# Attention and feed-forward over 192 features: products of 96 + 96 rows recut as 128 + 64, with the rests in pairs

**Trace summary.** The page is one execution under the profiler, slowest core; times in us unless marked ns, Lnnn a source line. Parts: engine busy times, 40 slices in busy tenths (PEclk is TensorE's granted clock), DMA queues, the critical chain, the costliest instruction groups (busy, mean ns, idle before and its releaser), DMA issues.

```text
span 123.1 us, 3440 instructions
## 1 busy us (share of the span) xinstructions
PE 118.6 (96%) x1178; PEld 79.8 (65%) x1178; DVE 69.8 (57%) x273; ACT 60.3 (49%) x192; POOL 40.8 (33%) x100
## 2 busy tenths in 40 slices
PE   6999999999999999999999999998999999999992
PEld 2264856765675554687658446996545998875891
DVE  2498787576686779775998812659421453100311
ACT  2211403992668769885799524856227026155000
POOL 6351273000003944955597624783000003000000
PEclk9999999999999999999999999999999999999999
DMA  3999998016557770387210000000000000000011
GB/s 97 213 240 231 223 319 242 15 48 179 162 150 221 209 153 0 103 235 201 62 34 0 5 0 5 0 3 0 5 0 5 0 3 0 5 32 0 8 43 61
DMA packets 8192, 10.80 MB, mean 88 GB/s; under 512 B 1408, under 2 KB 6880, under 8 KB 8176
## 3 DMA queue, kind: packets, MB, share of 16 engines
q1 hardware_dynamic: 7552, 9.89, 30.7%
q10 hardware_dynamic: 336, 0.34, 1.7%
q0 software_dynamic: 288, 0.36, 1.2%
HBM read 4.84 MB, written 0.44 MB: 43 GB/s over the span
## 4 chain that ended last, share of the span: by engine, by line
PE 94%; DVE 3%; ACT 1%; issue 1%
PE psum L802 13%; PE psum L914 10%; PE psum L942 10%; PE psum L816 9%; PE psum L865 8%; PE psum L952 7%; PE psum L881 7%; PE psum L925 7%; PE psum L738 6%; PE psum L852 5%; PE psum L907 2%; PE psum L793 2%; PE psum L840 2%; PE psum L874 2%; PE psum L768 1%; PE psum L931 1%
## 5 line engine op out<-in xcount | busy, mean ns | idle before, releaser
L474 ACT ACTIVATE att<-att,nmax 128x288 f32<-128x288 f32 x36 | 19.2, 536 | 0.8 <-DVE nmax L663 0.7
L456 POOL TENSOR_SCALAR att<-att,rsum 128x256 f32<-128x256 f32 (+1 forms) x36 | 17.4, 485 | 0.4 <-DVE rsum L600 0.4
L663 DVE CUSTOM_DVE_ANT_0 att<-psum,att 128x288 f32<-128x288 f32 x36 | 14.7, 453 | 3.1 <-PE psum L865 2.0
L453 POOL TENSOR_SCALAR textw<-att,rsum 128x32 f32<-128x32 f32 x32 | 9.4, 294 | 14.8 <-DVE rsum L600 14.7
L425 POOL TENSOR_TENSOR rstd<-vareps,neghalf 128x1 f32<-128x1 f32 (+2 forms) x6 | 4.5, 755 | 23.9 <-DVE vareps L569 23.9
L914 PE MATMUL psum<-attT,v 128*32 128x288 f32 x192 | 12.5, 408 | 0.0
L816 PE MATMUL psum<-wv_s,xnT 96*128 96x384 f32 (+2 forms) x32 | 12.4, 519 | 0.0
L942 PE MATMUL psum<-xnT,w_s 96*128 96x256 f32 (+1 forms) x48 | 12.2, 408 | 0.0
L942 PEld LDWEIGHTS psum<-xnT,w_s 96*128 96x128 f32 x48 | 9.0, 190 | 2.7 <-issue 0.5
L865 PE MATMUL psum<-kc,qc 64*128 64x288 f32 x64 | 10.7, 435 | 0.0
L357 POOL DMA_DIRECT2D att<-tpos x8 | 4.1, 521 | 19.3 <-ACT tpos L349 19.3
(11 more groups left out here) (112 smaller groups left out, 195.3 us busy)
## 6 DMA issues: line engine op xcount, KB each, us to landing
att<-tpos SPq DMA_DIRECT2D x32, 144.0 KB, 2.8
w_s<-in_w SPq DMA_DIRECT2D x2, 576.0 KB, 13.6
wv_s<-in_wv SPq DMA_DIRECT2D x1, 576.0 KB, 8.5
wo_s<-in_wout SPq DMA_DIRECT2D x1, 576.0 KB, 10.9
wqT_s<-in_wqT SPq DMA_DIRECT2D x1, 386.0 KB, 9.5
wq_s<-in_wq SPq DMA_DIRECT2D x1, 384.0 KB, 10.8
wk_s<-in_wk SPq DMA_DIRECT2D x1, 384.0 KB, 10.7
out_h<-xn SPq DMA_DIRECT2D x4, 96.0 KB, 1.7
```

The lines of the kernel that those rows point to most:

```text
L453: nc.gpsimd.tensor_scalar(textw[:, (b * H // 4 + grp) * 2 + t, q * NT:(q + 1) * NT], e[:, NP:N], rsum[:, g:g + 1], 1.0, ALU.mult, ALU.mult ...
L456: nc.gpsimd.tensor_scalar(e, e, rsum[:, g:g + 1], 1.0, ALU.mult, ALU.mult).then_inc(weights_done, 1)
L474: nc.scalar.activation(e, e, ACT.Exp, bias=nmax[:, g:g + 1], scale=-1.0, accum_out=esum[:, g:g + 1]).then_inc(exp_done, 1)
L663: last = nc.vector.tensor_tensor_reduce(e, bank[:, 0:N], e, -1.0, BIG, ALU.add, ALU.min, nmax[:, g:g + 1])
```

**Timings so far.**

| What | Value |
|---|---|
| time, median of 3 runs | 125.6 us (125.31 to 126.67) |
| time of the profiled execution | 124.92 us |
| its span in the profile | 123.1 us |
| granted TensorE clock, mean | 0.998 |
| VectorE busy | 69.8 us (57%), 273 instructions |
| ScalarE busy | 60.3 us (49%), 192 instructions |
| GpSimd busy | 40.8 us (33%), 100 instructions |
| VectorE busy, 40 to 60 us | 15.37 of 20 us |
| ScalarE busy, 40 to 60 us | 15.71 of 20 us |
| one product of `vt`, 96 rows x 192 columns (line 828) | mean 328 ns |
| one product of `y`, 128 rows x 192 columns (line 925) | mean 330 ns |
| `vt:1` on TensorE (line 828, 16 instructions, at 10.91 us) | 0.86 us |

**Task.**

```python
h = _L0_tok_ref(x, L0_tok_w, L0_tok_b)          # fake-quantised patches @ weights, (2, 256, 192)
h = jnp.concatenate([h, txt], axis=1)           # (2, 288, 192)
# attention on _layernorm(h): 8 heads, DK = 64, DV = 96
q = (x @ Wq) ; k = (x @ Wk) ; v = (x @ Wv)      # over 192 features
q = q / DK ** 0.5
content_logits = einsum('bhid,bhjd->bhij', q + rel_content_bias, k)
pos_k = central_mask_embed(n, F) @ Wpos
pos_logits = relative_shift(einsum('bhid,hjd->bhij', q + rel_pos_bias, pos_k))
attn = softmax(content_logits + pos_logits, axis=-1)
h = h + (einsum('bhij,bhjd->bhid', attn, v) @ Wout + bout)
# feed-forward on _layernorm(h), 192 -> 768 -> 192
h = h + gelu(x @ in_weight.T + in_bias) @ out_weight
```

**Patch.** The 192 features are cut as 128 + 64. The tokens are kept with their last 64 features twice, on partitions 0 to 63 and 64 to 127 of the second piece (the normalisation writes them a second time, and the transpose puts them there). The 64-row rests of the weights lie on the upper half (`q`, even columns of `v`, even units of `f1`) or on the lower half (`k`, the other `v` and `f1`), in new tiles `wqk_s`, `wvt_s` and `w1t_s` with loads of their own. Up to six neighbouring items of these kinds form a run: ahead of the first, TensorE does the rests of all of them, upper and lower in turn, and then each item its product of 128 rows. ORDER is new as a whole. The bias row is gone: the folded bias is added when the bank is emptied (`biasb`); the folded weights are made in a transposed form first (`waT`) and then transposed (`wa`). `vt` takes four heads of both images in place of eight heads of one. The splitting into bf16 parts moves from VectorE to GpSimd.

```diff
--- before.py
+++ after.py
-WARM = {("peak",): 12, ("posg",): 4, ("tok", 1): 4, ("xnT", 0): 2, ("vt", 1): 2}
+WARM = {("peak",): 12, ("posg",): 4, ("tok", 1): 4, ("xnT", 0): 2, ("vt", 0): 2}
...
     peak>V posg>A tok:1>V tok:2>V xnT:0>A
-    vt:1>A
-    xnT:1>A wa>A tok:3>V tok:4>V xnT:2>A v:1.0>V norm:3.4 v:2.1>V k:0.0>A v:1.1>V q:0.1>A q:0.2>A
-    aT:2>A aT:1>V ta>V
-    xnT:4>A v:2.0>A xnT:3>A
-    T:0.2>V T:0.0>A T:0.3>V T:0.7>A T:0.1>V T:0.10>A T:0.4>V T:0.9>A aT:0>A T:0.5>V T:0.6>A
...
+    vt:0>A waT>A vt:1>A
+    xnT:1>A wa>A xnT:2>A tok:3>V tok:4>V v:1.1>V v:2.1>V q:0.3>A norm:3.4 k:0.3>V q:0.1>A q:0.2>V xnT:3>A xnT:4>A
+    ta>V aT:1>A aT:2>V
+    k:0.0>A q:0.0>A v:4.0>V k:1.0>V
+    T:0.2>A T:0.6>V T:0.15>A T:0.11>V T:0.3>A T:0.8>A T:0.12>V T:0.0>A T:0.4>V T:0.5>A T:0.1>A T:0.9>A T:0.13>V
+        T:0.7>A aT:0>A T:0.10>V
+    v:3.1>V q:1.2>A v:4.1>V k:0.1>A v:2.0>A q:1.1>A
+    s:0>V s:1>V exp:0 s:2>V s:3>V
+    T:0.14>V aT:3>A T:0.16>A exp:1 T:0.17>A aT:4>V
+    q:1.0>V k:1.3>A
+    T:1.2>A T:1.3>V recip:0 T:1.1>A T:1.7>V exp:2 T:1.11>A T:1.5>V T:1.0>V T:1.4>A recip:1 T:1.8>A
+    s:6>V s:7>V exp:3 recip:2 s:4>V s:5>V exp:4 s:11>V s:12>V exp:5
...
+    f1:0.3>A f1:0.2>A
+    y:3>V y:4>V moments:3.4.0 f1:0.0>A root:3.4.0 f1:0.1>A f1:0.5>A norm:3.4.0 f1:0.4>A f2:1>V x2T:3>A x2T:0>A
+        x2T:4>A f2:2>V f1:1.1>A f1:1.3>A f1:1.2>A f1:1.0>A f1:1.4>A f1:1.5>A f2:4>V
     f2:0>V
-    f2:4>V f2:2>V f2:3>V
+    f2:3>V
...
+RUN = 6
+
+
+def lower_half(item):
+
+
+    kind, key, _ = item
+    if kind == "v":
+        return key[1]
+    if kind == "f1":
+        return key[1] % 2
+    return int(kind == "k")
+
+
+def shared_runs(items):
+
+
+    runs, first = {}, 0
+    while first < len(items):
+        last = first + 1
+        if items[first][0] in ("q", "k", "v", "f1"):
+            while last < len(items) and last - first < RUN and items[last][0] in ("q", "k", "v", "f1"):
+                last += 1
+            runs[first] = last
+        first = last
+    return runs
+
...
-        wq_s = sb("wq_s", [KP, KT, HDK])
-        wk_s = sb("wk_s", [KP, KT, HDK])
+        wq_s = sb("wq_s", [TP, HDK])
+        wk_s = sb("wk_s", [TP, HDK])
+        wqk_s = sb("wqk_s", [TP, HDK])
         wqT_s = sb("wqT_s", [128, PAIRS, D + 1])
 
-        wv_s = sb("wv_s", [KP + 1, KT, HDV + H * NB])
+        wv_s = sb("wv_s", [TP, HDV + H * NB])
+        wvt_s = sb("wvt_s", [TP, VW + H * NB])
+        biasb = sb("biasb", [TP, H * NB])
         wo_s = sb("wo_s", [128, OC, D])
-        w1_s = sb("w1_s", [KP, KT, HID * 128])
+        w1_s = sb("w1_s", [TP, HID * 128])
+        w1t_s = sb("w1t_s", [TP, HID // 2, 128])
         w2_s = sb("w2_s", [128, HID, D])
         posw = sb("posw", [F, HDK + NB])
         mask_words = sb("mask_words", [KA, REL + TREL], I16)
         mask = mask_words[:].bitcast(BF16)
         own = sb("own", [KA, U])
-        gpos = sb("gpos", [128, PAIRS, 2 * NB])
+        gpos = sb("gpos", [128, PAIRS, 32])
+        waT_s = sb("waT_s", [128, 2 * TP + 1])
...
-            sp.dma_start(wv_s[0:KP, :, 0:HDV], wv).then_inc(ld["wv"], 16)
+            sp.dma_start(wv_s[:, 0:HDV], wv).then_inc(ld["wv"], 16)
+            sp.dma_start(wvt_s[:, 0:VW], wv_tail).then_inc(ld["wvt"], 16)
             sp.dma_start(wqT_s[:], wqT).then_inc(ld["wqT"], 16)
             sp.dma_start(wq_s[:], wq).then_inc(ld["wq"], 16)
+            sp.dma_start(wqk_s[:], wqk).then_inc(ld["wqk"], 16)
             sp.dma_start(colv[:], cols).then_inc(ld["cols"], 16)
...
+            split = [0]
+
+            def split_done(ins):
+
+                split[0] += 1
+                ins.then_inc(a_step, 1)
+                pool.wait_ge(a_step, split[0])
+
+            wait_zeroed(pool, "a3")
+            for n in a_order:
+                wait_emptied(pool, *(("v", n, VH - 1) if n else ("ta",)))
+                rows = TP if n else B * NT
+                part, rest = a3[0:rows, n], arow[0:rows, n]
+                split_done(nc.gpsimd.tensor_copy(part[:, :, 0:NB], rest))
+                split_done(nc.gpsimd.tensor_tensor(rest, rest, part[:, :, 0:NB], ALU.subtract))
+                split_done(nc.gpsimd.tensor_copy(part[:, :, NB:2 * NB], rest))
+                split_done(nc.gpsimd.tensor_tensor(part[:, :, 2 * NB:3 * NB], rest, part[:, :, NB:2 * NB],
+                                                   ALU.subtract))
...
-                    src = bank[:, 0:KT * H * NB].rearrange("p (k f) -> p k f", k=KT)
-                    nc.scalar.activation(wv_s[0:KP, :, HDV:], src[0:KP], ACT.Copy, scale=DK ** -0.5)
-                    last = nc.scalar.copy(wv_s[BIAS:BIAS + 1, 0, HDV:], src[BIAS:BIAS + 1, 0, :])
+                    src = bank[:, 0:3 * TP].rearrange("p (k a f) -> p k a f", k=3, a=PAIRS)[:, :, :, 0:2 * NB]
+                    nc.scalar.copy(wv_s[:, HDV:].rearrange("p (a f) -> p a f", a=PAIRS), src[:, 0])
+                    nc.scalar.copy(wvt_s[REST:TP, VW:].rearrange("p (a f) -> p a f", a=PAIRS), src[REST:TP, 1])
+                    last = nc.scalar.copy(biasb[:].rearrange("p (a f) -> p a f", a=PAIRS), src[:, 2])
+                elif kind == "waT":
+
+                    nc.scalar.activation(waT_s[:, 0:D], bank[:, 0:D], ACT.Copy, scale=DK ** -0.5)
+                    nc.scalar.activation(waT_s[:, D:2 * TP], bank[:, TP:D], ACT.Copy, scale=DK ** -0.5)
+                    last = nc.scalar.copy(waT_s[:, 2 * TP:], bank[:, D:D + 1])
...
-                    nc.vector.tensor_scalar(xn[:, n, :], h[:, n, :], meanvar[:, n, 0:1], rstd[:, n:n + 1],
+                    nc.vector.tensor_scalar(xn[:, n, 0:D], h[:, n, :], meanvar[:, n, 0:1], rstd[:, n:n + 1],
+                                            ALU.subtract, ALU.mult)
+                    nc.vector.tensor_scalar(xn[:, n, D:], h[:, n, TP:], meanvar[:, n, 0:1], rstd[:, n:n + 1],
                                             ALU.subtract, ALU.mult).then_inc(xn_ready, 1)
...
-                    part = a3[0:rows, n]
-                    rest = arow[0:rows, n]
-                    nc.vector.tensor_copy(part[:, :, 0:NB], src).then_inc(a_step, 1)
+                    wait_emptied(dve, "wa")
+                    last = nc.vector.tensor_tensor(arow[0:rows, n], src,
+                                                   biasb[0:rows].rearrange("p (h f) -> p h f", f=NB), ALU.add)
                     if kind == "v":
-                        empty_v(nc.vector.tensor_copy, dve, *key, bank)
-                    dve.wait_ge(a_step, 3 * a_order.index(n) + 1)
-                    last = nc.vector.tensor_tensor(rest, src, part[:, :, 0:NB], ALU.subtract)
+                        last = empty_v(nc.vector.tensor_copy, dve, *key, bank)
                 elif kind == "v":
...
-                elif kind == "ta" or (kind == "v" and key[1] == VH - 1):
-                    wait_emptied(dve, kind, *key)
-                    nc.vector.tensor_copy(part[:, :, NB:2 * NB], rest).then_inc(a_step, 1)
-                    dve.wait_ge(a_step, 3 * a_order.index(n) + 2)
-                    nc.vector.tensor_tensor(part[:, :, 2 * NB:3 * NB], rest, part[:, :, NB:2 * NB],
-                                            ALU.subtract).then_inc(a_step, 1)
...
+            def v_columns(half):
+                return half * VW, VW + (H * NB if half == VH - 1 else 0)
+
+            def f1_columns(group):
+                return (0, NP) if group == 0 else (NP, N + NT)
+
+            def add_rest(i):
+
+
+                kind, key, _ = items[i]
+                bank = psum[:, i % 8, :]
+                half = lower_half(items[i])
+                rows = slice(half * REST, (half + 1) * REST)
+                if i >= 8:
+                    pe.wait_ge(emptied[items[i - 8][2]], emptied_upto[i - 8])
+                if kind == "v":
+                    n, columns = key
+                    pe.wait_ge(ld["wv"], 16)
+                    pe.wait_ge(ld["wvt"], 16)
+                    wait_emptied(pe, "xnT", n)
+                    if columns == VH - 1:
+                        wait_emptied(pe, "wa")
+                    _, width = v_columns(columns)
+                    nc.tensor.matmul(bank[:, 0:width], xnT[rows, 1, first_query(n):first_query(n) + TP],
+                                     wvt_s[rows, 0:width], start=True, stop=False)
+                elif kind == "f1":
+                    group, m = key
+                    pe.wait_ge(ld["w1"], 16)
+                    pe.wait_ge(ld["w1t"], 16)
+                    for n in ((1, 2), (3, 4, 0))[group]:
+                        wait_emptied(pe, "x2T", n)
+                    c0, width = f1_columns(group)
+                    nc.tensor.matmul(bank[:, 0:width], w1t_s[rows, m // 2, :], xnT[rows, 1, c0:c0 + width],
+                                     start=True, stop=False)
+                else:
+                    b, p = key
+                    pe.wait_ge(ld["w" + kind], 16)
+                    pe.wait_ge(ld["wqk"], 16)
+                    for n in (2 * b + 1, 2 * b + 2):
```

(154 more changed lines are left out.)

54 lines of the change are left out of this document (12 added, 42 removed).

**Outcome.**

| | before | after |
|---|---|---|
| time, median of 4 runs | 125.45 us (125.09 to 126.67) | 121.3 us (120.9 to 121.78) |
| profiled execution / its span | 124.92 / 123.1 us | 120.9 / 118.3 us |
| TensorE busy | 118.6 us | 112.6 us |
| VectorE / ScalarE / GpSimd busy | 69.8 / 60.3 / 40.8 us | 64.1 / 63.3 / 45.3 us |

What follows compares the result with a forecast made beforehand. The prediction took TensorE to bound the kernel nearly from end to end. It summed 125.6 - 8.7 (rests) + 1 (added steps) + 0.7 (waits) to about 118.5 us, and expected 118.3 us, between 115.8 and 121.8.

Steps and rivals of the forecast that it cites:

- the first half of each product: In q, k, v and f1 on TensorE: 128 rows take as long as 96, so 21.35 us stays.
- the saving on the rests: 64-row rests of q, k, v, f1 overlap in 18 pairs: 21.35 x 0.59 = 12.6 us, so 8.7 us go.
- TensorE bounds the kernel nearly from end to end: Whole kernel: TensorE is busy 118.6 us of the 123.1 us span.
- The additions: Folded bias weights and text values take extra steps, charged 1 us; waits between 40 and 60 us add 0.5 to 1 us.
- new waits: Between 40 and 60 us a faster TensorE waits in places for VectorE and ScalarE: 0.5 to 1 us more.
- The strongest way to the other side: First 60 us: TensorE waits over 8 us for free banks or bands; kernel ends about 127 us; slower given 0.03.

**Why the prediction was right, and which terms of the sum were off.**

The forecast was 118.3 us, in a range from 115.8 to 121.8; 121.3 us were measured, in the range and near its upper end. Faster by over 1% was given 0.93, and it was faster by 3.0%.

**The main cause is shown.** The kernel is faster because the 64-row rests of two products run at the same time on the two halves of TensorE's array. With the rests made full height, and everything else of the change left in place, they neither overlap nor change the size of the work, and the kernel took 126.16 us in place of 121.3. So the overlap, less what the steps between 128-row and 64-row work cost, is worth 4.9 us, and the rest of the change costs 1.1 us (its ratio to the kernel before was 1.0088); the two make up the 3.8 us that the change brought by its ratio (0.030 x 125.4). It is not that a product over fewer rows is shorter: with each rest done alone ahead of its own full product, rests and full products of 288 columns both took 0.68 us. And it is not the order of the work, which by itself gave a ratio of 0.999.

**The forecast that the first half of each product, 128 rows in place of 96, takes as long as before** was right within 0.9 us: full products took 20.65 us against 19.8 us for half of the four products before. Products of 96 and of 128 rows at the same width take the same time; with full-height rests all followed at 0.49 us for 288 columns. What there is more is in the first full product behind each run.

**The mis-sized term was the saving on the rests: half of 42.7 us, at 0.59 of its price, so that 8.7 us go.** TensorE's four products went down by 6.6 us, 2.1 us under the forecast. The base of 42.7 us was a sum of busy times, in which a product's end overlaps the next group's start; from start to start the four products took 39.65 us. And the ratio of 0.59, read from one block of eight score instructions, mixed two prices. Within a stretch of 64-row work a pair costs the time of one product, a ratio of 0.50: in the longest stretch of f1, products of 320 columns, the instructions of a pair start every 0.27 us, as full ones do. Each step into such a stretch and each step out of it costs about 0.2 us on top. The changed kernel has nine runs, so 18 such steps, less the two runs that stand right behind a block of scores, which is 64-row work itself: 16. Three quarters of 39.65, the full half and the rests at half their price, are 29.7 us, and 33.02 - 29.7 = 3.3 us, 0.2 us a step. With runs of one item, some 70 steps and no overlap, the four products took 12.0 us more of TensorE than before, 0.17 us a step, and the kernel 137.58 us. That the rests themselves took 12.4 us where the forecast had 12.6 was luck: the base was 1.5 us too high for a half, and the ratio, 0.62 measured, too low. The shortfall lies where the runs are short: f1 saved 2.2 us (forecast 2.5), q, k and v 4.4 (forecast about 6).

**The forecast that TensorE bounds the kernel nearly from end to end, so that what it saves comes off in full,** held in the traces and in part in the medians. Against the kernel with full-height rests, the four products took 6.6 us less and the traced spans differ by 6.5 us (124.8 and 118.3), but the medians by 4.9 us. The 1.7 us between are the distance of the two traced executions from the usual ones: the others had a median span of 123.6 us with full-height rests, 1.2 below the traced one, and of 118.9 in the changed kernel, 0.6 above it. What differs in a usual execution no trace here shows, and it stays open. Against the kernel before, TensorE's idle time between entries rose from 0.88 to 1.98 us, with a wait of 0.9 us for ScalarE ahead of a block of `o` and one of 0.6 us ahead of the first run. How little more could be had from TensorE alone is shown at the other end: with all rests left out, 12.4 us of TensorE, the kernel took 117.26 us, 4.0 us less, with 9.15 us of idle TensorE and a stretch at the lower clock.

**The additions.** The forecast charged 1 us for the added steps (folded weights and text values) and 0.7 us for new waits; the change with full-height rests cost 1.1 us, so 0.6 us less than both. By parts the charge was loose: the text values grew by 0.87 us, but the folded weights, which I had thought dearer, fell from 1.39 to 0.68 us of TensorE, as four products on 32 columns of the array each, side by side (eight instructions of 339 ns in 0.35 us), took the place of eight on 96 or 97. In the traces of before and after the spans differ by 4.8 us: 6.6 less in the four products, 0.7 less in the scores and 0.7 less in the folded weights, against 0.9 more in the text values, 1.1 more idle and about 1.3 more in all the rest. The sum itself was off by little: its terms give 118.6 us, not 118.5, and the forecast was put at 118.3 without a reason given.

**The strongest way to the other side, that the new order makes TensorE wait for free banks or for GpSimd's splits,** was a real danger, but of the old order. The new order alone gave a ratio of 0.999 (0.9959 to 1.002). With the new products and the old order the kernel took 129.32 us: 13 pairs of rests and 10 single ones in place of 18 pairs, 12 runs in place of 9, and 3.2 us of waits for GpSimd's splits. The order earns nothing itself; it makes the change possible.

**What to carry to other kernels.**

Products over 64 rows are worth pairing on the halves of the array only in stretches: a pair costs one product, and each step from 128-row to 64-row work, or back, costs nearly 0.2 us, which is 40% of one product of 288 columns. So gather the small products of several outputs ahead of the large ones, as far as free PSUM banks allow (here six at most; longer runs were not tried), and write the order of the work for it; with the small products scattered one by one the kernel took 12.4 us more than before the change. Count the time to be won from start to start, not from the busy times of overlapping groups, and take the price from both a short and a long stretch.

**What the runs showed of the hardware that was not expected.**

- A change between 128-row and 64-row products stops the loading of weights ahead. With each rest done alone ahead of its full product, no load ran for 0.39 us at each change, and products of 288 columns followed at 0.68 us, not 0.485.
- Matmuls on different halves need not start in the order of the program. With the rests of each run sorted by half, all upper ones first, a lower one started at 16.10 us, ahead of upper instructions that come earlier in the program and started at 16.20 us and later. The sorting cost 1.4 us by the medians, not the 5 us that nine lost pairs would have.
- With all rests left out, after a pause of 2.07 us in TensorE's work the granted clock of the next 2.9 us slice was 0.5 (the level of 1.2 GHz) and of the one after it 0.8, where the changed kernel had 1.00 (2.4 GHz) from 14 to 36 us. After a later pause of 1.71 us in the same run it did not fall.
